# Joining up to four query blocks at once in the row-maximum search of an attention kernel, with some near key tiles moved

### What does this kernel compute?

```python
Q = _apply_rope((q @ Wq).reshape(1, 1024, 16, 64).transpose(0, 2, 1, 3), cos_q, sin_q)
K = jnp.repeat(_apply_rope(K4, cos_k, sin_k), 4, axis=1)      # K4, V4: kv @ Wk, kv @ Wv, 4 groups
V = jnp.repeat(V4, 4, axis=1)
scores = jnp.einsum('bhqd,bhkd->bhqk', Q, K) * D ** (-0.5)
rel = jnp.clip(jnp.abs(jnp.arange(Mq)[:, None] - jnp.arange(Nk)[None, :]), 0, 383)
scores = scores + rel_pos_bias[:, rel][None]
scores = jnp.where(mask, scores, -1e9)
out = jnp.einsum('bhqk,bhkd->bhqd', softmax(scores), V)
x = x + out_as_rows @ Wo                     # q is layernorm(x), kv is ctx_1024
x = x + jnp.tanh(layernorm(x) @ weight @ aux_weight1 @ aux_weight2 + bias)
```

### What was edited?

Successive far pieces of the same 512 keys whose query blocks lie at an even distance are joined by one instruction; in effect four pieces where it was two. A head's joins go from 20 + 21 to 11 + 11 (the two halves): from 3 single ones and 38 of two to 3 single ones and 19 of four. The copy buffers take the same memory, as three of four blocks where they were six of two. A join comes two steps after its last piece where it was three, and so do the folds behind it. In the first half of the queries the near tiles at steps 4 and 32 go to 6 and 34, in the second those at 15 and 30 go to 13 and 29, and one near piece of the second half's search goes from step 15 to 16. GpSimd's steps, which follow from the near tiles' places, move with them: 4, 32, 66 and 81 become 6, 34, 64 and 80.

```diff
--- before.py
+++ after.py
@@ -9,6 +9,7 @@
 
 
 
+import itertools
 from contextlib import ExitStack
 
 import concourse.bass as bass
@@ -81,7 +82,7 @@
 A_BUFS = 3
 S_BUFS = 3
 P_BUFS = 8
-SEEN_BUFS = 6
+SEEN_BUFS = 3
 STEPS = HALVES * TILES
 assert STEPS % S_BUFS == 0 and STEPS % 2 == 0 and P_BUFS % 2 == 0
 LEAST = -3.0e38
@@ -107,7 +108,7 @@
 
 
 
-BAND_PLACES = ((4, 8, 12, 16, 20, 24, 28, 32, 36, 40), (5, 10, 15, 20, 25, 30, 35))
+BAND_PLACES = ((6, 8, 12, 16, 20, 24, 28, 34, 36, 40), (5, 10, 13, 20, 25, 29, 35))
 BAND_TURN = (BAND[0].index(LOAD_TILES), 0)
 
 
@@ -129,7 +130,7 @@
 
 
 
-NEAR_JS = ((5, 9, 13, 17, 21, 26, 31, 36, 41, 46), (15, 19, 23, 27, 31, 35, 39))
+NEAR_JS = ((5, 9, 13, 17, 21, 26, 31, 36, 41, 46), (16, 19, 23, 27, 31, 35, 39))
 DOUBLE_J = 25
 
 
@@ -162,8 +163,10 @@
 
     far, joins = FAR[u][BLOCKS:], []
     while far:
-        n = 2 if len(far) > 1 and ORDER[u][far[0]][0] < ORDER[u][far[1]][0] and piece_width(
-            ORDER[u][far[0]][1]) == piece_width(ORDER[u][far[1]][1]) else 1
+        c = ORDER[u][far[0]][1]
+        rows = [r for r, _ in itertools.takewhile(lambda piece: piece[1] == c, (ORDER[u][i] for i in far))]
+        n = max(n for n in range(1, len(rows) + 1)
+                if rows[:n] == list(range(rows[0], rows[n - 1] + 1, max(rows[min(1, n - 1)] - rows[0], 1))))
         joins.append(far[:n])
         far = far[n:]
     return joins
@@ -181,7 +184,7 @@
 
 
 SHIFT = 17
-JOIN_LAG = 3
+JOIN_LAG = 2
 NEAR_LAG = 0
 FOLDS = 3
 AFTER_STEPS = FOLDS + 5
@@ -309,7 +312,7 @@
         self.table = words[:, 0:2 * TABLE].rearrange("p (b n) -> p b n", b=2)
         self.near_sum = words[:, 3584:4096].bitcast(BF16).rearrange("p (b n) -> p b n", b=2)
         self.best = words[:, 4096:6144].bitcast(BF16).rearrange("p (u r n) -> p u r n", u=HALVES, r=BLOCKS)
-        self.seen = words[:, 6144:9216].bitcast(BF16).rearrange("p (b i n) -> p b i n", b=SEEN_BUFS, i=2)
+        self.seen = words[:, 6144:9216].bitcast(BF16).rearrange("p (b i n) -> p b i n", b=SEEN_BUFS, i=BLOCKS)
 
         self.s_qs = [sem(f"a_qs{u}") for u in range(HALVES)]
         self.s_tab = sem("a_tab")
@@ -457,7 +460,7 @@
             return
         w = piece_width(ORDER[u][i][1])
         rows = [ORDER[u][piece][0] for piece in pieces]
-        rows = slice(rows[0], rows[-1] + 1, max(rows[-1] - rows[0], 1))
+        rows = slice(rows[0], rows[-1] + 1, max(rows[min(1, len(rows) - 1)] - rows[0], 1))
         done = joins_before(h, u) + k
         seeking.read(dve, h, u, i)
         after(dve, seeking.s_best, done)
```

### Where does the old version spend its time?

One profiled execution on the slowest core, in us unless ns is written; L12 is line 12 of the kernel. 1 busy time (PEld: TensorE's weight loads), 2 busy tenths in 40 slices (PEclk: granted clock), 3 DMA queues, 4 the chain that ended last, 5 costly groups with the idle time before them and its releaser, 6 DMA issues.

```text
span 1845.4 us, 48233 instructions
## 1 busy us (share of the span) xinstructions
PE 1774.3 (96%) x18614; PEld 1133.6 (61%) x18614; DVE 1749.2 (95%) x2767; ACT 1627.0 (88%) x3225; POOL 475.6 (26%) x420
## 2 busy tenths in 40 slices
PE   4897999999999999999999999999999999999998
PEld 1353666666666666666666666666666666666667
DVE  7897999999999999999999999999999999999996
ACT  3777999999999999999999999999999999999964
POOL 4753212222222212232222212232222212132220
PEclk9999999999999999999999999999999999999999
DMA  8674000000113000000113000000113000000100
GB/s 276 202 225 159 7 7 23 6 28 7 38 37 96 7 7 26 3 29 6 41 34 95 8 27 8 2 29 6 41 40 90 8 27 7 7 24 6 36 2 13
DMA packets 49062, 80.35 MB, mean 44 GB/s; under 512 B 6432, under 2 KB 27936, under 8 KB 48832
## 3 DMA queue, kind: packets, MB, share of 16 engines
q1 hardware_dynamic: 48832, 77.26, 13.2%
HBM read 58.71 MB, written 18.53 MB: 42 GB/s over the span
## 4 chain that ended last, share of the span: by engine, by line
PE 67%; DVE 9%; issue 9%; ACT 6%; ACTq 0%; DVEq 0%
PE o_ps L1426 15%; PE s_ps L1407 14%; PE s_ps L1408 14%; PE a_ps L388 14%; PE o_ps L1428 8%; ACT prob L1457 3%; DVE s_ps L1497 2%; DVE words L464 2%; ACT words L423 2%; DVE prob_lo L1508 2%; DVE words L477 1%; PE s_ps L1208 1%; PE a_ps L397 0%; PE a_ps L1196 0%; DVE near_top L486 0%
## 5 line engine op out<-in xcount | busy, mean ns | idle before, releaser
L1457 ACT ACTIVATE prob<-s_ps 128x512 f32<-128x512 f32 x1632 | 984.5, 621 | 116.4 <-DVE s_ps L1497 105.3
L1508 DVE TENSOR_TENSOR prob_lo<-prob 128x1024 bf16<-128x1024 f32 (+1 forms) x816 | 866.7, 1065 | 31.5 <-ACT prob L1457 27.5
L423 ACT ACTIVATE words<-a_ps 128x512 bf16<-128x512 f32 x1392 | 843.4, 613 | 11.7 <-PE a_ps L388 9.7
L1426 PE MATMUL o_ps<-values,prob 128*128 128x129 f16 x6528 | 787.5, 221 | 5.1 <-DVE prob_lo L1508 3.9
L1428 PE MATMUL o_ps<-values,prob_lo 128*128 128x65 f16 x6528 | 744.2, 193 | 0.0
L1426 PEld LDWEIGHTS o_ps<-values,prob 128*128 128x128 bf16 x6528 | 604.7, 98 | 210.0 <-issue 9.6
L1428 PEld LDWEIGHTS o_ps<-values,prob_lo 128*128 128x128 bf16 x6528 | 588.1, 98 | 187.0
L1562 POOL TENSOR_TENSOR prob_lo<-prob 128x512 bf16<-128x512 f32 x272 | 338.7, 1245 | 1250.0 <-DVE prob_lo L1508 1250.0
L1407 PE MATMUL s_ps<-q_hihi,k_hilo 128*128 128x512 f16 x1632 | 618.1, 379 | 4.2 <-ACT prob L1457 4.2
L388 PE MATMUL a_ps<-k_seek,q_seek 128*128 128x512 f16 (+1 forms) x1664 | 609.6, 372 | 11.1 <-PEq L552 6.5
L1408 PE MATMUL s_ps<-q_low,k_high 128*128 128x512 f16 x1632 | 618.3, 379 | 0.0
(11 more groups left out here) (133 smaller groups left out, 596.7 us busy)
## 6 DMA issues: line engine op xcount, KB each, us to landing
words<-bias_scr SPq DMA_DIRECT2D x16, 896.0 KB, 4.7
v_scr<-vst SPq DMA_DIRECT2D x13, 516.0 KB, 4.8
values<-v_scr SPq DMA_DIRECT2D x24, 258.0 KB, 2.9
k_scr<-parts SPq DMA_DIRECT2D x12, 512.0 KB, 4.0
k_hilo<-k_scr SPq DMA_DIRECT2D x48, 128.0 KB, 3.0
q_scr<-parts SPq DMA_DIRECT2D x8, 512.0 KB, 4.1
q_hihi<-q_scr SPq DMA_DIRECT2D x64, 64.0 KB, 2.2
ctxT<-in_ctxT SPq DMA_DIRECT2D x13, 256.0 KB, 5.7
```

The costliest lines, as they stand in the source:

```text
L423: act.activation(to, seeking.a_ps[:, bank(u, i), 0:w], ACT.Copy).then_inc(seeking.s_copy, 1)
L1426: pe.matmul(acc, prob_hi[:, buf(h, s), rows, 1], values[:, t, :], start=(place == 0 and r % 2 == 0), stop=False, skip_group_check=True)
L1457: act.activation(prob[:, buf(h, s), :], s_ps[:, s % S_BUFS, :], ACT.Exp, scale=1.0 / SCALE).then_inc(s_exp, 1)
L1508: dve.tensor_tensor(prob_lo[:, bufs, :], prob[:, bufs, :], prob_hi[:, bufs, :, 1], ALU.subtract).then_inc(s_lo, 1)
```

### How long did it take before?

| what | value |
|---|---|
| median of 3 runs | 1850.57 us (1847.53 to 1850.96) |
| profiled execution, its own time | 1847.3 us |
| span of the profile | 1845.4 us |
| PE (TensorE) busy | 1774.3 us, 96% |
| DVE (VectorE) busy | 1749.2 us, 95% |
| ACT (ScalarE) busy | 1627.0 us, 88% |
| POOL (GpSimd) busy | 475.6 us, 26% |
| chain that ended last | PE 67%, DVE 9%, issue 9%, ACT 6% |

### What was predicted before the run?

TensorE was taken as the bound, with VectorE nearly a second. About 8 us of TensorE's waits and about 1 us in the projection stage come off: 1850.6 - 9 = 1841.6, so about 1842 us, range 1832 to 1855 us.

### Did it help?

New time over old: 0.9956, so close to no change.

The kernel with the change takes 1840.61 us in the median of 6 runs (1839.88 to 1842.76), the kernel before 1849.31 us (1847.53 to 1850.96): a ratio of 0.9956, 95% interval 0.9945 to 0.9967, so 8.7 us or 0.44% faster. The profiled execution took 1842.76 us, its span is 1840.8 us. The two profiles differ by 4.6 us only, because one is the slowest of its six runs and the other among the fastest of its own.

What follows compares the result with a forecast made beforehand.

Steps and rivals of the forecast that it cites:

- about half of TensorE's waiting would come back: From 200 to 1800 us, about half of TensorE's 16 us of waiting was expected back, 8 us.
- TensorE bounds it, and only its waits can come back.: Steady stretch: TensorE stands still only 1.7 us in 200 and keeps all its work, so little of 47 us counts.
- the ceiling of 16 us: TensorE's waits from 200 to 1800 us: 9.8 us near-piece reduction, 3.7 us low parts, 2.5 us exponentials.
- A merger saves 154 ns, 47 us in all.: VectorE's joins: two of two cost 1,368 ns, one of four about 1,214; 19 mergers a head, 16 heads.
- 1,214 ns were worked out: Estimated time of a join of four on VectorE: 684 + 2 x 265 ns.
- The room on VectorE lets the waits come back.: VectorE, busy 194.5 us in 200, would lose some 2.5 points of share; TensorE's waits on it could come back.
- A join of four before a near tile's bias, at the tiles at steps 24 and 34, could make it 17 us slower.: Two places a head: exponential and scores wait 530 ns each, 17 us against 9 saved, about 1859 us; slower 0.16.
- About 1 us in the projection stage.: Projection stage, where one search runs: about 1 us expected to be saved.

### Why the prediction came out right in time, and where its reasons were wrong

**The time.** 1842 us were predicted (1832 to 1855, faster by over 0.2% with a chance of 0.64); 1840.6 us were measured, 0.44% faster than the kernel before. That the time came so near is in part luck: that about half of TensorE's waiting would come back was a guess with no sum behind it, and what came back is the balance of one spot won and another lost.

**The main cause of the outcome.** The gain is made once a head: the half of 51 steps in which one head gives way to the next went from 52.01 to 51.57 us, and 15.5 times 0.44 us are 6.8 of the 8.7 us. It is a balance of two spots. At the matmul that brings the row of the search's maximum into PSUM, TensorE had waited 0.65 us for VectorE to read a near piece that stood behind the search's last small operations. With the joins and folds two steps after their pieces and not three (the lag) these operations end a step earlier and that wait is gone (9.8 us over 15 heads before, 0.2 us after); it is gone in every kernel with the lag of two or down to 0.2 us a head, and 0.5 to 0.8 us long in every one with three. The second spot gave back 0.27 us a head: at the turn from one head to the next, where TensorE needs ScalarE's copy of the finished output sums, the step takes 0.58 us more than the usual 0.997, where it took 0.31 us more.

**"TensorE bounds it, and only its waits can come back."** Right. A half without such stalls takes 51.10 us before and after, and no kernel went under that. A head had 103.11 - 102.20 = 0.91 us to give, some 14 us in all, near the ceiling of 16 us that was read from the waits; about half came back, as was said.

**"A merger saves 154 ns, 47 us in all."** Wrong by more than a factor of two. The mean of a record was taken for the time that the instruction keeps the engine. From start to start a join of two takes 0.60 us and one of four 1.13 us, so a merger saves 0.07 us, and VectorE's busy time fell by 18.4 us. The join of four itself was sized well: 1,214 ns were worked out, 1,216 recorded. The time came out right all the same, because the 47 us never went into the sum.

**"The room on VectorE lets the waits come back."** This is the step that failed. The joins of four alone, with the lag left at three and the tiles where they were, freed 19 us of VectorE and made the kernel 1.34% slower (1873.3 us). The lag of two alone, with nothing freed, made it 0.21% faster (1845.7 us). What decides is where the work stands in VectorE's order. The joins of four do take part: with the lag of two and the new places but joins of two the kernel took 1852.8 us, as the half that had taken 51.10 us then took 51.90 us, and with joins of four it was back at 51.10. In that kernel VectorE was busy 1770.5 us, 21 us more than before with the same instructions; more of them were stretched beside GpSimd's (111 low parts of one step where it was 82, and 30 joins where it was none, from 200 to 1800 us).

**"A join of four before a near tile's bias, at the tiles at steps 24 and 34, could make it 17 us slower."** The places were right, the price was not. In the kernel after, VectorE and ScalarE at the tile at 34:

```profile
1025.46 1.22 DVE L467 TENSOR_TENSOR words<-words 128x2048 bf16<-128x2048 bf16 x1
1026.59 0.75 DVE L1500 SCALAR_TENSOR_TENSOR s_ps<-words,keep,s_ps 128x512 f32<-128x512 f32 x1
```

```profile
1027.38 0.60 ACT L1460 ACTIVATE prob<-s_ps 128x512 f32<-128x512 f32 x1 [0.93 <-DVE s_ps L1500]
```

ScalarE waits 0.93 us here and 0.64 us at the tile at 24, but TensorE's score matmuls keep their usual distance of 1.00 us or less around both, so nothing was lost there. It cost time elsewhere, in kernels without all parts of the change. With the lag left at three, joins of four stood directly before other biases and ScalarE waited up to 1.27 us for one. With the lag of two and the old places the join of four held the bias of the near tile at step 4. The exponential of that tile stands in ScalarE's order before the copy of the output sums that TensorE needs at the turn, and the step there was 0.84 us over the usual: the kernel took 1850.7 us, 0.04% over before. Moving that tile alone to step 6, behind the copy, brought it to 0.25 us and the time to 1836.8 us. So of the moved tiles this one pays. All moved together with the near piece give 0.58 us at the turn and 1840.6 us. What brings it back from 0.25 to 0.58 is most likely the near piece moved from step 15 to 16: in all four kernels with it at 16 ScalarE copies a far piece directly before the copy of the sums and the turn is 0.58 us or more, and with it at 15 there is no such copy. No run moved it alone.

The Trainium skill, Perfetto Trace Analysis, section Optimizing Scalar/DVE Operations, says that where VectorE is not saturated but causes bubbles on other engines, breaking instructions up may let work be completed sooner. The runs with the lag of three and the old places fit that: the two-block joins were faster there, and merging them cost 1.34%. With the lag of two and the moved tiles the merged joins were the faster ones, by 0.6%, so here it depended on the order around them.

**"About 1 us in the projection stage."** Likely, not shown. The first row came at 166.6 us where it was 164.6, but TensorE's granted clock from 80 to 120 us was 0.87 in that profile and 1.00 in the one before. Among profiles with the same clock there, the first row came earlier with joins of four: at 1.00 at 162.7 us (two kernels) against 164.6 with joins of two, at 0.91 at 164.9 against 166.9, at 0.87 at 166.2 and 166.6 against 167.5 and 169.0. That is 1 to 3 us, from one profile of each kernel, and it would account for the 1.9 us that the heads do not.

### What carries over to other kernels?

Take what a merged instruction saves from start to start in the timeline, not from the mean of the records. Before merging on an engine that others wait for, look at what stands behind each merged instruction, and shift the lag or the neighbours so that no instruction that the bounding engine depends on at once is next in line: a wait of ScalarE for 0.93 us cost nothing in one place here, and one of 0.64 us ahead of the copy at the turn cost 0.6 us a head. A cheap clock for this is a matmul that comes once a round: its starts show in which round, and in which step, time is lost, and a part of a change that is worth nothing or harms, as the other three moved tiles and the near piece here, taken together, shows at once when it is left out. Look also at what comes into the slot that a moved piece leaves: here it was a copy, directly before the one that TensorE waits for.

### What did the runs show of the hardware?

- VectorE begins the next instruction about 80 ns before the record of the last one ends, so sums of records overstate its work: the joins' records fell by 52 us (428.0 to 376.2), its busy time by 18.4 us.
- VectorE's instructions can take longer beside GpSimd's, but not all do. Low parts of one step (128x512) are recorded at 0.68 to 0.69 us alone and at 0.87 to 1.09 us beside an instruction of GpSimd (82 of 265 in the kernel before, 97 in the kernel after). The near tiles' biases stay at 0.75 us and joins of four at 1.21 to 1.22 us beside it. Of the joins of two 30 took 1.0 to 1.22 us in the kernel with the lag of two and the new places, and none did in the kernel before.
- TensorE's waits in the profile are shorter than the stalls: at the turn of a head in the kernel with joins of four, lag two and old places the score matmuls lie 1.84 us apart, 0.84 over the usual, and the wait shown is 0.68 us. The record of a 512-column matmul is 379 ns long where these follow each other in 0.22 us, and hides the rest.
- TensorE's granted clock changes from run to run. In the runs beside the experiments the kernel before took 1847.2 to 1849.2 us where the mean over its span was 0.996, and 1850.8 to 1851.7 us where it was 0.993, against a gain of 8.7 us studied here. In the profiles the projection stage differs most (0.87 to 1.00 from 80 to 120 us). From 200 to 1740 us the clock is 1.00, the full 2.4 GHz, in every profile; the kernel after has a short stretch at 1.2 GHz behind that (0.89 from 1750 to 1765 us).
